# A three-level wavelet convolution: reordering transposes, Haar steps and statistics within one channel's period

## What was changed

The order within a period changes on three engines; what is computed does not. On TensorE, `transposes` of groups 0 and 1 of the next channel move from between units 0 and 1 to behind unit 2, and groups 2 and 3 from behind unit 2 to behind the first matmuls of unit 3, so `haar_2` follows unit 1 at once and no longer waits for a transpose group. The bank of each user of `S` is assigned anew. On ScalarE both `high_1` stand ahead of `normalise` piece 0 and `high_2` ahead of pieces 1 and 2. On VectorE the first two pieces of `chan_stats` stand at the period's start, ahead of `low_1`, and the others are spread between the units.

```diff
-        S_OF = {"h1a": 0, "h1b": 1, "t0": 0, "t1": 1, "h2": 0, "t2": 1, "t3": 0, "t4": 1, "t5": 0, "t6": 1}
+        S_OF = {"h1a": 0, "h1b": 1, "h2": 0, "t0": 1, "t1": 0, "t2": 1, "t3": 0, "t4": 1, "t5": 0, "t6": 1}
@@ ScalarE
-                if more:
-                    normalise(ch + 1, 0)
                 for h in range(2):
                     high_1(ch, h)
                 if more:
+                    normalise(ch + 1, 0)
+                high_2(ch)
+                if more:
                     normalise(ch + 1, 1)
-                    for g in (0, 1):
-                        high_t(ch + 1, g)
-                high_2(ch)
-                if more:
                     normalise(ch + 1, 2)
-                    for g in (2, 3):
+                    for g in range(4):
                         high_t(ch + 1, g)
@@ VectorE
+                if stats:
+                    chan_stats(ch + 4, 0, 2)
                 for h in range(2):
                     low_1(ch, h)
                 final(ch, 0)
+                if stats:
+                    chan_stats(ch + 4, 2, 3)
+                low_2(ch)
+                if stats:
+                    chan_stats(ch + 4, 3, 4)
+                final(ch, 1)
+                if stats:
+                    chan_stats(ch + 4, 4, 5)
+                final(ch, 2)
                 if more:
                     for g in (0, 1):
                         low_t(ch + 1, g).then_inc(t_low, 1)
                 if stats:
-                    chan_stats(ch + 4, 0, 2)
-                low_2(ch)
-                if stats:
-                    chan_stats(ch + 4, 2, 3)
-                final(ch, 1)
-                if stats:
-                    chan_stats(ch + 4, 3, 5)
-                final(ch, 2)
+                    last = chan_stats(ch + 4, 5, 8)
                 if more:
                     for g in (2, 3):
                         low_t(ch + 1, g).then_inc(t_low, 1)
-                if stats:
-                    last = chan_stats(ch + 4, 5, 8)
@@ TensorE
             def free_for_t(ch, g):
-                if g < 2:
-                    return h1_low, at(2, ch - 1, g + 1)
-                if g == 2:
-                    return t_low, at(NG, ch, 2)
-                if g == 3:
+                if g == 0:
+                    return h1_low, at(2, ch - 1, 2)
+                if g == 1:
                     return h2_low, at(1, ch - 1, 1)
                 return t_low, at(NG, ch, g - 1)
@@ haar_2
                 wait(pe, h1_low, at(2, ch, 2))
-                if not past_end(ch + 1):
-                    wait(pe, t_low, at(NG, ch + 1, 1))
@@ period
                 own(ch, 0, begun[0]).then_inc(o_done, 1)
-                if more:
-                    transposes(ch + 1, 0)
-                    transposes(ch + 1, 1)
                 wait(pe, fin, at(UNITS, ch, 0))
                 own(ch, 1, begun[1])
                 haar_2(ch)
...
                 own(ch, 2, begun[2]).then_inc(o_done, 1)
                 if more:
+                    transposes(ch + 1, 0)
+                    transposes(ch + 1, 1)
+                wait(pe, fin, at(UNITS, ch, 2))
+                own(ch, 3, begun[3])
+                if more:
                     transposes(ch + 1, 2)
                     transposes(ch + 1, 3)
-                wait(pe, fin, at(UNITS, ch, 2))
-                own(ch, 3, begun[3])
                 outer(ch, 3, begun[3])
```

More of the change, by code:

```diff
@@ L378, in _ @@
                 if more:
-                    normalise(ch + 1, 1)
-                    for g in (0, 1):
-                        high_t(ch + 1, g)
+                    normalise(ch + 1, 0)
                 high_2(ch)
                 if more:
+                    normalise(ch + 1, 1)
                     normalise(ch + 1, 2)
-                    for g in (2, 3):
+                    for g in range(4):
                         high_t(ch + 1, g)
```

## The program it belongs to

```python
def _L0_conv_ref(x, base_w, base_b, base_scale, wconv_w, wscale):
    cur = x                                    # (8, 96, 224, 224) float32
    level_coeffs = []
    for i in range(3):
        co = haar2d(cur)                       # 2x2 sums and differences, half size
        cur = co[:, :, 0]
        flat = dwconv(co.reshape(B, C * 4, h, w), wconv_w[i]) * wscale[i]   # 5x5 depthwise
        level_coeffs.append(flat.reshape(B, C, 4, h, w))
    next_ll = jnp.zeros_like(level_coeffs[-1][:, :, 0])
    for i in reversed(range(3)):
        next_ll = ihaar2d(level_coeffs[i].at[:, :, 0].add(next_ll))
    return dwconv(x, base_w) * base_scale + base_b.reshape(1, C, 1, 1) + next_ll

x = x + _L0_conv_ref(_gn(x), ...)              # _gn: group norm, 32 groups of 3 channels
```

## Baseline

| | before |
|---|---|
| median of 3 runs | 2003.52 us |
| profiled execution, own time / span | 2006.58 us / 2004.8 us |
| TensorE matmul busy | 1819.1 us (91%) |
| VectorE busy | 1492.1 us (74%) |
| ScalarE busy | 978.1 us (49%) |
| GpSimd busy | 963.7 us (48%) |
| DMA, mean over the span | 183 GB/s, q1 63.5% of the 16 engines' span |
| granted TensorE clock | 0.996 |

### Profiler output for the unedited kernel

One profiled execution on the slowest core, in us unless ns is written; L12 is line 12 of the kernel. 1 busy time (PEld: TensorE's weight loads), 2 busy tenths in 40 slices (PEclk: granted clock), 3 DMA queues, 4 the chain that ended last, 5 costly groups with the idle time before them and its releaser, 6 DMA issues.

```text
span 2004.8 us, 93435 instructions
## 1 busy us (share of the span) xinstructions
PE 1819.1 (91%) x41696; PEld 1656.3 (83%) x41696; DVE 1492.1 (74%) x3294; ACT 978.1 (49%) x1682; POOL 963.7 (48%) x964
## 2 busy tenths in 40 slices
PE   0589999999999999999999999999999999999996
PEld 0478888888888888888888888888888888888886
DVE  7388777878777878777777777787877787878763
ACT  3245545454545454545454545454554545454542
POOL 0045454554545454545454546454545454545545
PEclk9999999999999999999999999999999999999998
DMA  8856666666666666666666666666666666666643
GB/s 236 203 153 181 190 185 182 188 180 200 171 179 189 195 176 191 182 196 175 194 176 193 175 193 180 191 183 184 188 191 176 189 187 185 188 184 195 183 112 102
DMA packets 148223, 365.97 MB, mean 183 GB/s; under 512 B 24657, under 2 KB 61521, under 8 KB 147537
## 3 DMA queue, kind: packets, MB, share of 16 engines
q1 hardware_dynamic: 147824, 360.00, 63.5%
HBM read 194.56 MB, written 165.35 MB: 180 GB/s over the span
## 4 chain that ended last, share of the span: by engine, by line
issue 52%; POOL 48%; POOLq 0%
POOL X L283 38%; POOL N L270 10%; POOLq L153 0%; POOLq L49 0%; POOLq L270 0%; POOLq L850 0%
## 5 line engine op out<-in xcount | busy, mean ns | idle before, releaser
L624 PE MATMUL O<-TW,XH 64*128 64x96 f16 (+3 forms) x16128 | 1072.3, 217 | 30.4 <-DMA TW<-table 20.2
L624 PEld LDWEIGHTS O<-TW,XH 64*128 64x128 f16 (+1 forms) x16128 | 782.1, 95 | 111.8 <-issue 71.9
L624 PE MATMUL O<-TW,XL 64*128 64x96 f16 (+3 forms) x8064 | 826.6, 216 | 3.9 <-issue 3.9
L283 POOL TENSOR_TENSOR X<-X,N 112x448 f32<-112x448 f32 x768 | 768.9, 1040 | 7.5
L270 POOL TENSOR_TENSOR N<-N 112x448 f32<-112x448 f32 x192 | 194.6, 1034 | 1028.9 <-ACT N L352 1028.9
L520 DVE SCALAR_TENSOR_TENSOR X<-O,X 112x448 f32<-112x448 f32 (+2 forms) x960 | 510.1, 574 | 60.2 <-PE O L624 56.5
L624 PEld LDWEIGHTS O<-TW,XL 64*128 64x128 f16 (+1 forms) x8064 | 517.6, 96 | 5.8 <-issue 5.6
L313 ACT ACTIVATE XH<-S 128x448 f16<-128x448 f32 x672 | 334.7, 542 | 374.7 <-PE S L617 298.9
L497 DVE TENSOR_TENSOR XL<-S,XH 128x448 f16<-128x448 f32 x672 | 395.0, 620 | 86.5 <-ACT XH L313 77.4
L456 DVE BATCH_NORM_STATS2 ST<-X 112x6 f32<-112x448 f32 x768 | 438.3, 616 | 2.7 <-DMA X<-in_x 2.6
L617 PE MATMUL S<-ident,XN 112*128 112x112 f32 x2688 | 338.0, 264 | 82.4 <-DVE XL L504 60.6
(11 more groups left out here) (56 smaller groups left out, 452.7 us busy)
## 6 DMA issues: line engine op xcount, KB each, us to landing
X<-in_x SPq DMA_DIRECT2D x384, 392.0 KB
out<-X SPq DMA_DIRECT2D x384, 392.0 KB
TW<-table SPq DMA_DIRECT2D x384, 72.0 KB, 2.4
TW<-table SPq DMA_DIRECT2D x384, 30.0 KB, 3.2
table<-X SPq DMA_DIRECT2D x2, 3360.0 KB, 25.1
table<-EA SPq DMA_DIRECT2D x1, 2400.0 KB, 34.4
table<-X SPq DMA_DIRECT2D x2, 672.0 KB, 12.1
table<-EA SPq DMA_DIRECT2D x1, 480.0 KB, 24.0
```

The source lines that it names most:

```text
L283: op = nc.gpsimd.tensor_tensor(v[:, :, a, :, :], v[:, :, a, :, :], n, ALU.add)
L624: op = nc.tensor.matmul(bank, lhs, rhs, start=not begun[0], stop=True, skip_group_check=True)
```

## Timing with the edit

Change in run time: +4.6%.

The changed kernel takes 2095.3 us (median of 4 runs, 2087.09 to 2110.15) beside 1998.16 us for the kernel before (1990.88 to 2005.14): a ratio of 1.046, interval 1.042 to 1.051. It is slower by 4.6%.

A forecast was written before the change was run, and what follows sets the result against it. TensorE's order of work was taken as the bound; 0.7 us saved and 1 us stall left 19.1 + 0.9 to 1.0 us a period, 10 to 20 us more over 92 periods: 2012 us, range 1955 to 2045.

The forecast's parts named there:

- What bounds the kernel, and what the change removes: TensorE's order of work is the period, about 19.9 us; 0.7 us waiting before first transposes goes, 67 us over 96 periods.
- The wait that was forecast as likeliest: Head of VectorE's period: first two statistics wait for the load's last part, landing near 1026.0, giving TensorE 1 us of stall.
- The place of TensorE's stop: TensorE, 0.7 us early, wants the bank of unit 0's addition by about 1028.2; the addition ends near 1029.2.
- Half of the sum remains: the period settles near 20.0 to 20.1 us.: Half of gain plus stall remains per period, 0.9 to 1.0 us on 19.1; 10 to 20 us more over 92 periods.
- the forecast's own rule: Loads hang on the previous period, so longer periods let them land earlier in the next; half of gain plus stall remains.
- Nothing else stands in the way: 1937 us undisturbed, 1940 us if the load lands in time: Rival: last part lands within 3.2 us of issue, VectorE is not held, 0.7 us saving remains; faster by over 1%: 0.30.

The follow-up runs named there:

- the fastest variant: Changed kernel with first statistics put back, statistics of channels 5 to 94 read from the channel before, tap tables issued ahead of the last load part: 1967.94 us, ratio 0.982.

## Review

### Why the prediction was wrong

**What bounds the kernel, and what the change removes: right for an undisturbed period.** TensorE's order is the period, and its one standing stop in front of the first transposes, 0.7 us, did go. The shortest full period fell from 19.3 to 18.4 us, even 0.2 us more than the stop itself.

**The wait that was forecast as likeliest is the one that acted, and it is the main cause of the outcome.** The forecast said that the first two statistics, moved to the head of VectorE's period, would wait for the last part of the load of the channel four ahead, and would hold the work behind them that TensorE needs. In the trace VectorE waits there 284.8 us in 81 periods (2.6 us before), and TensorE 102.3 us at the second Haar step. Shown by the runs: with those statistics alone put back behind unit 0's addition the kernel took 2013 us, with them left at the head but reading data already loaded 1980 us, and with them alone moved in the kernel before 2168 us. The loss sits in that one place, in its wait and not in its work.

**The place of TensorE's stop was wrong.** The forecast put it at the PSUM bank that unit 0's addition frees. The changed kernel's matmuls have no recorded wait for that addition; they stop one step earlier, at the second Haar step, for the remainders. In an undisturbed period that step starts 1.9 us before TensorE needs the bank, and the addition ends only 1.1 us behind the remainders. By the forecast's own figures (remainders ready at 1028.1 us, needed 1.6 us after the first transposes, which in the trace before began to wait at 1025.94 us) there was already a stop of 0.6 us there that it did not count.

**The size failed in the sum.** The forecast reckoned 2012 us, with 2045 us as the upper end; 2095 us came. It expected 10 to 20 us more than before; the two profiled executions differ by 79.8 us, and their rows divide that:

| | us |
|---|---|
| wait before the first transposes, gone | -60.6 |
| wait at the second Haar step, new | +102.3 |
| matmuls busy for longer, the same matmuls | +20.4 |
| stops of TensorE that no semaphore explains, 30.6 to 44.5 | +13.9 |
| other small waits and gaps | +3.8 |

- *"Half of the sum remains: the period settles near 20.0 to 20.1 us."* This left 10 to 20 us of added wait; the first two rows leave 41.7 us. Part of it is the landing time of the load, put at 4.4 us after issue: between 300 and 1900 us the statistics start 4.84 us after it (median of 70, from 4.40 to 5.47), and by the forecast's own rule the missing 0.4 us are worth 0.2 us a period, some 20 us (an estimate). Another 0.1 us a period, some 9 us, is a slip in the sum: 19.9 less 0.7 is 19.2, not 19.1. And the period does not settle: every short one is followed by a long one, which stops TensorE for up to 3.4 us in one piece. The mean is 20.68 us.
- *The clock was not in the sum.* The granted clock fell from 0.996 to 0.975. With only two levels, 1.00 and 0.50, that is 2 x 0.025 x 2084.6 = 104 us at 1.2 GHz, against 2 x 0.004 x 2004.8 = 16 us before. At most half of the 88 us more is lost, 44 us (an estimate: matmuls that wait at half clock lose nothing); the growth of the busy time by 20.4 us for the same matmuls is the part that shows without any estimate. In the kernel before, stops of 0.7 us in most periods cost no clock; one of 3.2 us was followed by about 6 us at half, and most half-clock stretches of the changed kernel last 3.4 us.
- *Waits for instructions were not in the sum.* The stops without a semaphore grew by 13.9 us. Between 300 and 1900 us, all 41 of the kernel before, 37 of 38 of the changed kernel and 49 of 51 of the fastest variant end 1.15 to 1.7 us after a DMA packet of kind "instruction" has landed; at points taken at random 9 to 10% would. So TensorE waits there for its own program.

**"Nothing else stands in the way: 1937 us undisturbed, 1940 us if the load lands in time" was wrong too.** With the statistics put back, TensorE was idle for 184.8 us, as long as in the kernel before (185.7 us), and the kernel stood at 1.004 of the one before. The 60.6 us that the order removes had come back in three parts: the same load, now awaited in the middle of VectorE's period, held the remainders of the first transposes and so transposes 2 and 3 (24.4 us in 52 waits), unit 0's addition was waited for (10.7 us), and the stops without a semaphore grew from 30.6 to 55.1 us. Without any wait for the load it took 1985 us; with the tables of filter taps issued ahead of the last load part as well, 1968 us, 1.8% under the kernel before where the forecast counted 3.3%. Each constraint that was lifted uncovered another one after 28 and 17 us. The rest to 1937 us stands in the waits for instructions (59.1 us over the whole span there) and in the clock that the longest of them cost (0.985); why they are longer in the new order stays open, and no run lifted them.

### What to carry to other kernels

An instruction moved to the front of an in-order engine's period takes its wait along, and hands it to all that stands behind it: before moving it, look for when its data lands, not for how long it runs. A row that hardly ever waits may owe that to its place alone; the distance to its input has to be read from the timeline (here the statistics ran 7.3 us after the issue of their last load part, and a load takes 4.8 us: so by these figures no place more than 2.5 us earlier is free). On TensorE one stop of 3 us was dearer here than four of 0.7 us, since the half clock followed only the long ones, so a jittering wait costs more than its mean. And a stop with no recorded releaser is worth a look at the DMA view of its few microseconds: a packet of kind "instruction" that lands about 1.4 us before the stop ends points to an engine that waits for its program, which a new order of the same instructions can make worse (27.0 to 30.6 us in the two kernels with the old order, 44.5 to 59.1 us in the six with the new one).

### What the runs showed of the hardware

- Loads of 392 KB took 4.4 to 5.5 us from issue to the statistics that waited for them, in a kernel moving 176 GB/s on average. The last store of a slot held its load back for longer: in the period shown the store was issued at 1593.60 and the load that waits for it went out at 1600.10, 6.5 us later, with another load issued in between; in the kernel before it was 5.9 us (1015.70 to 1021.64).
- TensorE's clock was granted at half for about 6 us after a 3.2 us stop, while the engine was already fully busy again. Of the 23 half-clock stretches between 105 and 1950 us of the changed kernel, 21 lasted 3.4 us and two 6.8 us; each followed a stop of 1.6 to 3.4 us.
- TensorE waits for its own instructions at times: of its stops without a releaser between 300 and 1900 us, all 41 of the kernel before and 49 of 51 of the fastest variant end 1.15 to 1.7 us after a 16 KB packet of kind "instruction" has landed. They were at most 1.6 us long in the kernel before and up to 3.2 us in that variant, where the packet of the five longest started only after the stop had begun. Why it starts late was not found.
